# Feature turns placed three work items behind a burst, instead of right behind it, in a pairwise-interaction kernel

## The chip, the cores and the metric

The kernel runs on 1 core of one Trainium2 chip. The metric is the device time of one execution in microseconds (us), given as the median of several runs.

## The reference, cut to what matters

For each of 2048 samples, 32 embedding rows of 64 numbers are gathered, one from each table. For each of the 496 pairs of features (i < j) a bilinear form with its own 64 x 64 matrix is computed. The 32 row sums, the 496 forms and 16 dense numbers go through a small network (528 + 16 to 512 to 256 to 1).

```python
e = jnp.stack([tbl_0[ids[:, 0]], ..., tbl_31[ids[:, 31]]], axis=1)   # 2048 x 32 x 64
z = jnp.sum(x, axis=-1)
outer = jnp.einsum('bpd,pde,bpe->bp', x[:, II, :], kernels, x[:, JJ, :])
h = jnp.concatenate([z, outer, dense_ctx], axis=1)
h = jnp.maximum(h @ W_top1 + b_top1, 0.0)
h = jnp.maximum(h @ W_top2 + b_top2, 0.0)
y = h @ W_top3
```

All of it is float32.

## The kernel before, in words

The batch goes in 8 chunks of 256 samples; two chunks make a stack of 512, on which the network (the "tower") runs. Within a chunk these steps exist:

- **gather** (GpSimd, L352): four tables' rows for the 256 samples come by 8 indirect DMAs into one of three `x_rows` buffers, or, for the first two quads of a chunk, into `octet`. A quad is four features, so a chunk has 8 quads. A gather waits until the buffer's earlier quad has been turned and summed.
- **turn** (TensorE, L391): four transposes bring a quad from `x_rows` or `octet` into the PSUM bank `ps_x`; ScalarE (`copy_x`, L603) copies it to one of 12 slots of `x_sb`. "Turn 3.5" is quad 5 of chunk 3 here. A turn waits for the gather and for `ps_x` to be emptied.
- **sum z** (VectorE, L541): the row sums of that quad. It stands right behind its turn in the order.
- **unit** (TensorE, `stage1`, L439): 4 matmuls on 64 rows and 256 samples for up to 8 pairs, into a slot of `ps_t`. VectorE multiplies the result by the other feature (L569, or L565 and L566) into `product`. A chunk has 48 units, u0 to u47.
- **cross** (TensorE, `stage1_cross`, L443 to L455): the same for pairs of the first 8 features with certain rows, in batch-major form; 16 of them to a chunk, c0 to c15. VectorE multiplies (L581), then ScalarE adds up (`sum_cross`, L621 to L631) in two half sums of eight ACTIVATE each. c4 and c5 use row 10, which lies in quad 5.
- **burst** (TensorE, `stage2`, L459 to L466): 16 matmuls on 32-column tiles that add up the products of four units into `ps_z`.
- **tower steps** (`extra`, `cross turn`, `h1`, `h2`, `y`): one at a time. They use the same bank `ps_x` as the turns.

Units and crosses together are called users, since each takes one of three slots of `ps_t`. `slot_free` (L417) makes TensorE wait until VectorE is done with the user three before.

Every engine runs through one list, `ORDER`, which `whole_order` (L122) writes at build time, and takes from it the events that concern it. A burst is put into the list three users (`LAG`) behind its last unit. When `settle` (L152) puts a burst in, it also puts one other thing right behind it: a turn, if one is due by `may_turn` (L139, table `TURN_AT`), else a tower step if one is left. Bursts come every five or six users; what lies between two of them is called a run here.

A cross waits for the copy of its quad in this way (`stage1_cross`); a unit does so at the first unit of a quad:

```python
if t == 0:
    pe.wait_ge(aux_emptied, AUX[("turn", c * QUADS + m // 2)] + 1)
```

Each matmul on float32 is two records in the trace, so that a unit is x8, a cross x4 and a burst x32 there; a transpose is one record.

Of the kernel before, what the change touches and what calls it, by code (L numbers as in the profile page):

```python
# [70 lines left out]
K_ORDER = (*range(ZFULL), EXTRA_BANK, CROSS_BANK)  # L71

LAG = 3


LAST = STACKS - 1
# [13 lines left out]
def unit_row(u):  # L90
    return UNITS[u][0][0]
# [25 lines left out]
def cross_at(c, n):  # L117

    return max(quad_start(CROSS_ROWS[n // TILES] // 2), 3 * n) if c == 0 else 3 * n


def whole_order():  # L122

    order = []
    due = []
    towers = []
    turned = 0  # L130
    users = 0

    def turn():
        nonlocal turned
        order.append(("turn", turned))
        order.append(("sum z", turned))
        turned += 1

    def may_turn(c, u):  # L139

        if turned >= ALL_QUADS:
            return False
        at, q = divmod(turned, QUADS)
        if q < AHEAD:
            at, q = at - 1, q + QUADS
        return (c, u) >= (at, TURN_AT[q]) and not (c == 0 and turned < QUADS)

    def tower():
        step, s, *n = towers.pop(0)
        order.append((step, s, *n))  # L150

    def settle(c, u):  # L152
        nonlocal due
        for at, event in [d for d in due if d[0] <= users]:
            order.append(event)
            if event[0] != "burst":
                continue
            if event[1] == CHUNKS * BURSTS - 2:
                assert not towers and turned == ALL_QUADS
                order.append(("extra", LAST))  # L160
                continue
            if event[1] % (2 * BURSTS) == 2 * BURSTS - 1 and event[1] != CHUNKS * BURSTS - 1:
                towers.extend((step[0], event[1] // (2 * BURSTS), *step[1:]) for step in TOWER)
            if may_turn(c, u):
                turn()
            elif towers:
                tower()
        due = [d for d in due if d[0] > users]

    turn()  # L170
    turn()
    for c in range(CHUNKS):
        n = 0
        for u in range(NU):
            q = unit_row(u) // 2
            while turned <= c * QUADS + q:
                turn()
            order.append(("unit", c * NU + u))
            users += 1
            if u % BURST == BURST - 1:  # L180
                due.append((users + LAG, ("burst", (c * NU + u) // BURST)))
            settle(c, u)
            if c == 0 and 1 <= turned < QUADS and u >= TURN_FIRST[turned]:
                turn()
            while n < CROSS and u >= cross_at(c, n):
                while turned <= c * QUADS + CROSS_ROWS[n // TILES] // 2:
                    turn()
                order.append(("cross", c * CROSS + n))
                users += 1
                due.append((users + LAG, ("cross sum", c * CROSS + n, 0)))  # L190
                due.append((users + LAG + 1, ("cross sum", c * CROSS + n, 1)))
                n += 1
                settle(c, u)
                if c > 0 or n % 2 == 0:
                    break
        assert n == CROSS
    order.append(("h1 begin", LAST, 0))
    users += 2 * LAG
    settle(CHUNKS, 0)
    assert not towers  # L200
    return order + TAIL
# [533 lines left out]
```

## Time and profile before

| | |
|---|---|
| median of 3 runs | 857.51 us (857.47 to 857.61) |
| the profiled execution, its own time | 859.11 us |
| its span (first to last instruction) | 857.4 us |
| TensorE busy | 817.8 us, 95% of the span |
| VectorE busy | 632.2 us, 74% |
| ScalarE busy | 557.3 us, 65% |
| GpSimd busy | 484.6 us, 57% |
| mean granted TensorE clock | 0.988 |

Busy times of engines overlap. A matmul's record ends by a model, so merged TensorE rows overlap the next row by about 0.1 us; a step is best read as the distance between two starts.

### The profile page before, as it was taken

To read this page: it belongs to the slowest core of one execution; us is meant where nothing else is said; L and a number is where in the kernel's file an instruction comes from. 1 tells how busy PE (TensorE), PEld (TensorE's weight loads), DVE (VectorE), ACT (ScalarE), POOL (GpSimd) and SP (SyncE) were. 2 spreads that over 40 slices of the span, in tenths; PEclk is the share of its full clock that TensorE was granted. 3 is DMA by queue.
4 is the path that set the end of the run, shared out by engine and by line. 5 is a ranking of instruction groups with operands and counts; after the bars stand their busy time and mean duration, and the time that the engine had idled before them with its cause. 6 is when DMAs were issued, how large, how long until landed. Compare 5 with 4: busy or idle time off the path is not lost.

```text
span 857.4 us, 20852 instructions
## 1 busy us (share of the span) xinstructions
PE 817.8 (95%) x7232; PEld 495.3 (58%) x7232; DVE 632.2 (74%) x644; ACT 557.3 (65%) x4221; POOL 484.6 (57%) x518
## 2 busy tenths in 40 slices
PE   0489999999999999999999999999999999999998
PEld 0346566666666655566566655665556666655553
DVE  0358788888898677687788876877778888775550
ACT  0054898787677665577678755776667777764562
POOL 6777777777777547771477736772377745100000
PEclk9789999999999999999999999999999999999999
DMA  2456111111111001110011101110011100000000
GB/s 81 148 175 191 28 28 28 28 28 29 28 29 28 21 15 28 28 29 8 18 28 29 27 16 23 29 27 13 13 26 29 29 19 21 10 2 1 2 1 0
DMA packets 22553, 28.77 MB, mean 34 GB/s; under 512 B 10784, under 2 KB 11568, under 8 KB 22448
## 3 DMA queue, kind: packets, MB, share of 16 engines
q0 software_dynamic: 16384, 16.81, 8.7%
q1 hardware_dynamic: 6032, 10.62, 3.7%
q8 instruction: 57, 0.93, 0.5%
q14 instruction: 48, 0.39, 0.2%
q10 hardware_dynamic: 32, 0.01, 0.0%
HBM read 27.40 MB, written 0.01 MB: 32 GB/s over the span
## 4 chain that ended last, share of the span: by engine, by line
PE 92%; POOL 4%; issue 2%; ACT 1%; DMA 1%; DVE 0%; POOLq 0%; DVEq 0%
PE ps_t L439 42%; PE ps_z L466 21%; PE ps_t L455 13%; PE ps_x L482 7%; PE ps_x L398 4%; PE ps_x L495 3%; POOL x_rows L366 3%; POOL octet L366 2%; PE ps_t L482 2%; PE ps_t L495 1%; ACT cross_product L631 0%; DMA x_rows<-tbl,ids_sb 0%; PE ps_x L406 0%; DMA ids_sb<-ids 0%; PE ps_x L414 0%
## 5 line engine op out<-in xcount | busy, mean ns | idle before, releaser
L631 ACT ACTIVATE cross_product<-cross_product 128x64 f32<-128x64 f32 x2048 | 490.3, 244 | 11.5 <-DVE cross_product L581 7.7
L569 DVE TENSOR_TENSOR product<-ps_t,x_sb 128x1024 f32<-128x1024 f32 x320 | 379.8, 1216 | 153.3 <-PE ps_t L439 153.3
L366 POOL DMA_INDIRECT x_rows<-tbl,ids_sb x384 | 362.8, 945 | 207.9 <-issue 110.3
L439 PE MATMUL ps_t<-x_sb,k_sb 64*128 64x256 f32 x3072 | 390.7, 392 | 2.7 <-DVE cross_product L581 2.0
L631 ACT ACTIVATION_READ_ACCUMULATOR cross_product<-cross_product 128x1 f32 x2048 | 389.7, 190 | 0.0
L439 PEld LDWEIGHTS ps_t<-x_sb,k_sb 64*128 64x128 f32 x3072 | 284.5, 188 | 124.6 <-issue 42.0
L466 PE MATMUL ps_z<-product,selector 128*32 128x256 f32 x3072 | 186.4, 383 | 0.0
L581 DVE TENSOR_TENSOR cross_product<-ps_t,octet 128x1024 f32<-128x1024 f32 x128 | 155.2, 1213 | 6.3 <-PE ps_t L455 4.4
L466 PEld LDWEIGHTS ps_z<-product,selector 128*32 128x32 f32 x3072 | 90.2, 110 | 98.0 <-issue 46.6
L366 POOL DMA_INDIRECT octet<-tbl,ids_sb x128 | 121.1, 946 | 41.0 <-issue 38.4
L455 PE MATMUL ps_t<-kc_sb,x_sb 64*128 64x512 f32 x512 | 136.2, 611 | 0.0
L610 ACT COPY x_sb<-ps_x 128x512 f32<-128x512 f32 x64 | 37.4, 584 | 110.4 <-PE ps_x L398 110.4
L637 ACT ACTIVATE h_sb<-ps_x,columns_sb 128x512 f32<-128x512 f32 x13 | 8.9, 688 | 80.9 <-PE ps_x L482 80.9
L455 PEld LDWEIGHTS ps_t<-kc_sb,x_sb 64*128 64x128 f32 x512 | 46.9, 188 | 19.5 <-DVE product L569 12.5
L565 DVE TENSOR_TENSOR product<-ps_t,x_sb 128x512 f32<-128x512 f32 x64 | 43.5, 680 | 7.5 <-PE ps_t L439 7.5
L566 DVE TENSOR_TENSOR product<-ps_t,x_sb 128x512 f32<-128x512 f32 x64 | 43.5, 680 | 0.0
L398 PE MATMUL ps_x<-ident,x_rows 128*128 128x128 f32 x192 | 32.4, 293 | 9.9 <-DMA x_rows<-tbl,ids_sb 9.9
L398 PEld LDWEIGHTS ps_x<-ident,x_rows 128*128 128x128 f32 x192 | 20.7, 143 | 29.7 <-issue 18.3
L482 PE MATMUL ps_x<-z_sb,w_sb 128*128 128x512 f32 x78 | 37.1, 610 | 0.0
L548 DVE TENSOR_REDUCE extra_sb<-x_rows 128x8 f32<-128x512 f32 x48 | 32.3, 674 | 6.0 <-DMA x_rows<-tbl,ids_sb 6.0
L398 PE MATMUL ps_x<-ident,octet 128*128 128x128 f32 x64 | 11.4, 305 | 23.9 <-DMA octet<-tbl,ids_sb 23.9
L619 ACT COPY z_sb<-ps_z 128x256 f32<-128x256 f32 x24 | 8.8, 367 | 36.8 <-PE ps_z L466 36.8
(38 smaller groups left out, 157.0 us busy)
## 6 DMA issues: line engine op xcount, KB each, us to landing
k_sb<-kg SPq DMA_DIRECT2D x12, 512.0 KB, 4.3
x_rows<-tbl,ids_sb POOLq DMA_INDIRECT x384
octet<-tbl,ids_sb POOLq DMA_INDIRECT x128, 2.4
kc_sb<-kc SPq DMA_DIRECT2D x4, 512.0 KB, 5.6
w_sb<-w SPq DMA_DIRECT2D x1, 1280.0 KB, 10.2
w_sb<-w SPq DMA_DIRECT2D x1, 512.0 KB, 11.0
y<-y_sb ACTq DMA_DIRECT2D x16, 0.5 KB
ids_sb<-ids SPq DMA_DIRECT2D x1, 192.0 KB, 4.9
```

Of the source, the lines that this page charges most:

```text
L366: nc.gpsimd.indirect_dma_start(rows[:, t, f * D:(f + 1) * D], None, tables[4 * q + f], bass.IndirectOffsetOnAxis(ap=ids_sb[:, c // 2, n:n ...
L398: ins = pe.transpose(ps_x[:, at:at + P], rows[:, t, 2 * r * D:2 * (r + 1) * D], ident[:])
L439: ins = pe.matmul(ps_t[:, bank + side, h * CHUNK:(h + 1) * CHUNK], k_sb[rows, u, h, :], x_row(c, left // 2)[rows, :], start=True, stop=True)
L455: ins = pe.matmul(ps_t[:, bank + side, :], x_row(c, m)[rows, t * P:(t + 1) * P], kc_sb[rows, at, :], start=True, stop=True)
L466: ins = pe.matmul(ps_z[32 * n:32 * n + 32, :], selector[:, 30 - 2 * pair:62 - 2 * pair], product[:, (BURST * k + i) % PSLOTS, n, :], start ...
L482: ins = pe.matmul(bank, w1_sb[:, k, n * P:(n + 1) * P], z_tile(k, s), start=(k == tiles[0] == K_ORDER[0]), stop=(k == tiles[-1] and tiles ...
L565: dve.tensor_tensor(product[:, v % PSLOTS, 0:2, :], terms[:, 0:2, :], x_sb[:, slot, :, :], ALU.mult)
L566: ins = dve.tensor_tensor(product[:, v % PSLOTS, 2:4, :], terms[:, 2:4, :], right.to_broadcast([P, 2, CHUNK]), ALU.mult)
L569: ins = dve.tensor_tensor(product[:, v % PSLOTS, :, :], terms, right.to_broadcast([P, 4, CHUNK]), ALU.mult)
L581: dve.tensor_tensor(cross_product[:, v % CSLOTS, :, :], ps_t[:, bank:bank + 2, :], right, ALU.mult).then_inc(cross_product_ready, 1)
L610: act.copy(x_sb[:, g % XSLOTS, :, :].rearrange("p r n -> p (r n)"), ps_x[:]).then_inc(aux_emptied, 1)
L631: ins = act.activation(terms, terms, ACT.Copy, accum_out=cross_sb[:, s % 2, c % 2 * TILES + t, at:at + 1])
```

## The change

A turn that `settle` used to put right behind a burst is now put in when three further users have been issued. Tower steps stay right behind the burst. The turns that fall due in another way, in the first chunk, stay as they are.

```diff
+AMID = 3
@@ settle
         for at, event in [d for d in due if d[0] <= users]:
+            if event[0] == "due turn":
+                turn()
+                continue
             order.append(event)
@@
             if may_turn(c, u):
-                turn()
+                due.append((users + AMID, ("due turn",)))
             elif towers:
                 tower()
```

The line numbers of the changed file are 2 to 5 higher than those of the file before. 56 turns move, 1.0 to 7.7: eight in each of seven stretches as long as a chunk. Each brings its sum z and its ScalarE copy along. No instruction is added or taken away.

TensorE around turn 1.5 (L398; L403 in the changed file), from burst to burst. Before:

```order
L466 MATMUL ps_z<-product,selector 32x256 x16
L398 MATMUL ps_x<-ident,x_rows 128x128 x4
L439 MATMUL ps_t<-x_sb,k_sb 128x256 x12
L455 MATMUL ps_t<-kc_sb,x_sb 128x512 x2
L439 MATMUL ps_t<-x_sb,k_sb 128x256 x4
L466 MATMUL ps_z<-product,selector 32x256 x16
```

With the change:

```order
L471 MATMUL ps_z<-product,selector 32x256 x16
L444 MATMUL ps_t<-x_sb,k_sb 128x256 x12
L403 MATMUL ps_x<-ident,x_rows 128x128 x4
L460 MATMUL ps_t<-kc_sb,x_sb 128x512 x2
L444 MATMUL ps_t<-x_sb,k_sb 128x256 x4
L471 MATMUL ps_z<-product,selector 32x256 x16
```

The turn has moved from in front of the three units u10 to u12 to behind them, and stands now in front of c4, the cross of row 10.

ScalarE at the same place, from the copy of `z_sb` after the last burst of chunk 0 to that after the fourth of chunk 1. The copies of `x_sb` are those of turns 1.4, 1.5 and 1.6; each x8 of the ACTIVATE rows is one half sum. Before:

```order
L619 COPY z_sb<-ps_z 128x256
L610 COPY x_sb<-ps_x 128x512
L631 ACTIVATE cross_product,cross_sb<-cross_product 128x64 x48
L610 COPY x_sb<-ps_x 128x512
L631 ACTIVATE cross_product,cross_sb<-cross_product 128x64 x16
L610 COPY x_sb<-ps_x 128x512
L631 ACTIVATE cross_product,cross_sb<-cross_product 128x64 x16
L619 COPY z_sb<-ps_z 128x256
```

With the change:

```order
L624 COPY z_sb<-ps_z 128x256
L636 ACTIVATE cross_product,cross_sb<-cross_product 128x64 x16
L615 COPY x_sb<-ps_x 128x512
L636 ACTIVATE cross_product,cross_sb<-cross_product 128x64 x40
L615 COPY x_sb<-ps_x 128x512
L636 ACTIVATE cross_product,cross_sb<-cross_product 128x64 x24
L615 COPY x_sb<-ps_x 128x512
L624 COPY z_sb<-ps_z 128x256
```

The copy of turn 1.5 has moved behind one more half sum, the first of c3.

## Rows read from the trace of the kernel before

**Rows 1.** The page, part 1: busy time and share of each engine.

```profile
PE 817.8 (95%) x7232; PEld 495.3 (58%) x7232; DVE 632.2 (74%) x644; ACT 557.3 (65%) x4221; POOL 484.6 (57%) x518
```

**Rows 2.** Who waited for whom: total us, times, longest.

```profile
POOL x_rows L366 <- DVE extra_sb L548: 95.1, 14, 16.8
...
PEld ps_t L439 <- DVE product L569: 30.8, 84, 0.7
```

**Rows 3.** Timeline of TensorE around turn 1.5: start, length, instructions.

```profile
153.65 0.66 PE L398 MATMUL ps_x<-ident,x_rows 128*128 128x128 f32 x4
154.24 2.86 PE L439 MATMUL ps_t<-x_sb,k_sb 64*128 64x256 f32 x24
156.93 1.02 PE L455 MATMUL ps_t<-kc_sb,x_sb 64*128 64x512 f32 x4
157.89 1.14 PE L439 MATMUL ps_t<-x_sb,k_sb 64*128 64x256 f32 x8
158.96 1.93 PE L466 MATMUL ps_z<-product,selector 128*32 128x256 f32 x32
```

**Rows 4.** Timeline of VectorE in the same stretch.

```profile
153.98 0.68 DVE L548 TENSOR_REDUCE extra_sb<-x_rows 128x8 f32<-128x512 f32 x1
155.42 1.22 DVE L569 TENSOR_TENSOR product<-ps_t,x_sb 128x1024 f32<-128x1024 f32 x1 [0.76 <-PE ps_t L439]
156.56 0.68 DVE L565 TENSOR_TENSOR product<-ps_t,x_sb 128x512 f32<-128x512 f32 x1
157.16 0.68 DVE L566 TENSOR_TENSOR product<-ps_t,x_sb 128x512 f32<-128x512 f32 x1
```

**Rows 5.** Timeline of TensorE, the run behind turn 1.6, from its first unit to the burst.

```profile
161.41 2.00 PE L439 MATMUL ps_t<-x_sb,k_sb 64*128 64x256 f32 x16
...
166.06 0.42 PE L466 MATMUL ps_z<-product,selector 128*32 128x256 f32 x4
```

**Rows 6.** Timeline of TensorE in chunk 0: a run of only four units, no turn.

```profile
69.52 3.72 PE L439 MATMUL ps_t<-x_sb,k_sb 64*128 64x256 f32 x32
73.18 1.94 PE L466 MATMUL ps_z<-product,selector 128*32 128x256 f32 x32
```

**Rows 7.** Timeline of TensorE in chunk 0: turn 0.7 between two units.

```profile
99.86 1.14 PE L439 MATMUL ps_t<-x_sb,k_sb 64*128 64x256 f32 x8
100.92 0.66 PE L398 MATMUL ps_x<-ident,x_rows 128*128 128x128 f32 x4
101.51 1.13 PE L439 MATMUL ps_t<-x_sb,k_sb 64*128 64x256 f32 x8
102.48 1.02 PE L455 MATMUL ps_t<-kc_sb,x_sb 64*128 64x512 f32 x4
103.33 0.38 PE L439 MATMUL ps_t<-x_sb,k_sb 64*128 64x256 f32 x2
```

**Rows 8.** Timeline at turn 0.2, TensorE and ScalarE; unit u4 needs this turn.

```profile
34.98 1.11 PE L398 MATMUL ps_x<-ident,x_rows 128*128 128x128 f32 x4 [2.88 <-DMA x_rows<-tbl,ids_sb]
...
36.13 0.59 ACT L610 COPY x_sb<-ps_x 128x512 f32<-128x512 f32 x1 [9.37 <-PE ps_x L398]
...
36.82 0.80 PE L439 MATMUL ps_t<-x_sb,k_sb 64*128 64x256 f32 x2 [0.72 <-issue]
```

**Rows 9.** Timeline of ScalarE: the copy of turn 1.5.

```profile
154.34 0.59 ACT L610 COPY x_sb<-ps_x 128x512 f32<-128x512 f32 x1 [0.84 <-PE ps_x L398]
```

**Rows 10.** The page, part 5: the half sums' group (256 half sums of eight).

```profile
L631 ACT ACTIVATE cross_product<-cross_product 128x64 f32<-128x64 f32 x2048 | 490.3, 244 | 11.5 <-DVE cross_product L581 7.7
```

**Rows 11.** Timeline of TensorE: two waits in chunk 0, of 0.94 and 1.96 us.

```profile
55.26 0.66 PE L398 MATMUL ps_x<-ident,x_rows 128*128 128x128 f32 x4 [0.94 <-DMA x_rows<-tbl,ids_sb]
...
88.96 3.59 PE L439 MATMUL ps_t<-x_sb,k_sb 64*128 64x256 f32 x16 [1.96 <-DVE cross_product L581]
```

**Rows 12.** Stretches with these waits: busy of PE, PEld, DVE, ACT, POOL; granted clock; DMA.

```profile
53.50:55.50 2.00, 1.06 (x10) 0.63 (x7) 2.00 (x2) 0.00 (x0) 1.39 (x3) 1.00 0.11 23
88.90:92.20 3.30, 3.24 (x16) 2.54 (x16) 3.30 (x4) 3.30 (x30) 2.69 (x3) 0.50 0.13 30
```

## The prediction

> **What bounds the kernel now.** I read the page first: TensorE is busy 95% of the span, VectorE 74%, ScalarE 65% [rows 1]. TensorE's stream sets the end, so a change is worth what it adds to or takes from the distance between two bursts on TensorE. The table of waits comes next. TensorE's weight loads waited for VectorE's products 84 times, 30.8 us together and 0.7 us at the most [rows 2]. These are small waits, partly hidden behind matmuls still under way; they are what an order with its turns elsewhere could win. GpSimd waits for the sums z, 95.1 us in 14 waits [rows 2], so it is ahead with its gathers and not a bound. Last I read the timeline, by distances between starts.
>
> **A run as it is.** Turn 1.5 takes 154.24 - 153.65 = 0.59 us on TensorE, and the five users behind it 158.96 - 154.24 = 4.72 us [rows 3]. The reader should see two things in these. The cross in fourth place begins at 156.93 and the unit behind it at 157.89, 0.96 us later, because that unit takes the slot of the second user, whose product ends at 157.16 + 0.68 = 157.84 [rows 3, 4]. VectorE gets the first unit's result 1.18 us after that unit began (155.42) and then takes 1.14 us a product [rows 4], TensorE 0.86 us a user (103.33 - 102.48 = 0.85 [rows 7]). So VectorE falls behind within a run and catches up during the burst. The other kind of run, like that behind turn 1.6, takes 166.06 - 161.41 = 4.65 us [rows 5], with a smaller wait. The eight turns of a chunk divide evenly: quads 3, 4, 5 and 0 have runs of 4.72, quads 6, 7, 1 and 2 of 4.65. All 56 moved turns fall into runs of five users.
>
> **What a run would take without waits.** In chunk 0 a run of four units, too short for VectorE to fall behind, takes 73.18 - 69.52 = 3.66 us [rows 6]; with a fifth user at 0.86 it is 4.52. So the waits of a run cost 0.20 us or 0.13 us.
>
> **First term: the turn between users.** Rows 7 have just that, turn 0.7 between two units. The turn itself is again 101.51 - 100.92 = 0.59. The unit behind it takes 102.48 - 101.51 = 0.97, 0.11 more than 0.86. The unit in front of it takes 100.92 - 99.86 = 1.06; as the first behind a burst it would take 0.97 anyway (3.66 is two of 0.86, one of 0.97 and one of 0.97 in front of a burst), so the turn adds 0.10 to it. A turn between users therefore costs 0.59 + 0.10 + 0.11 = 0.80 us. Right behind a burst it costs 0.59: the unit that follows pays its 0.11 in either case, once. So each moved turn costs 0.21 us more.
> Against that stands the gain. With the turn behind the third user, the fourth begins some 0.8 us later, the fifth at about 4.3 us after the run's start, while the second's product ends 3.6 us after it (157.84 - 154.24). The wait is gone. Sum z, 0.68 us [rows 4], now lies between the third and the fourth product; it delays VectorE's last two products, which end about 7.6 us after the run's start, and the next run's first result comes to VectorE 5.3 + 1.87 + 1.18 = 8.4 us after it. VectorE still catches up.
> New length of a run with its turn: 4.52 + 0.80 = 5.32 us. Before: 4.72 + 0.59 = 5.31 and 4.65 + 0.59 = 5.24. Sum: 28 x 0.01 + 28 x 0.08 = **+2.5 us**. The gain and the loss nearly cancel. Rounding of 0.02 a run makes 1.1 us of doubt either way.
>
> **A rule weighed here.** What the rows charge is 0.10 into and 0.11 out of a turn among units, and nothing into a turn from a burst beyond what a unit behind a burst pays. By the Trainium skill, "TensorEngine Tiling (Array Packing)", Key Properties, a change of the tiling mode drains TensorE; units (64 rows), bursts (32 columns) and turns (the whole array) are three modes. If each change cost the same 0.105, the run would go from three changes to four, one more and not two, and take 4.52 + 0.59 + 0.105 = 5.22. The trace has 0.59 for a turn behind a burst and for one behind a unit [rows 3, 7], which speaks against that count; I keep 0.80 and take 5.22 as a rival.
>
> **Second term: turn c.5 stands right in front of its user.** c4 and c5 need quad 5. Before, three units lie between turn 1.5 and c4: 156.93 - 154.24 = 2.69 us, and the copy begins 0.69 us after the turn and takes 0.59 [rows 3, 9]. Now nothing lies between. TensorE must wait for the transposes to land, the copy and the signal back. The trace has this once: turn 0.2 and u4. There the copy begins at 36.13, takes 0.59 and the unit begins at 36.82, 0.10 us after the copy's end [rows 8]. The way up to the copy was 1.15 us, at the low clock; at the full clock it is the 0.69 of rows 3 and 9. So c4 begins 0.69 + 0.59 + 0.10 = 1.38 us behind the turn's start instead of 0.59: 0.79 us of wait, in each of chunks 1 to 7: 7 x 0.79 = **+5.5 us**.
> Bounds: a wait of 0.5 if the next loads overlap better than at turn 0.2; 1.3 if ScalarE comes late. What is queued there: the copy now stands behind the first half sum of c3. A half sum takes 490.3 / 256 = 1.92 us [rows 10]. Even begun only where the copy ended before, at 154.34 + 0.59 = 154.93, it ends at 156.85; the moved turn is in at 153.65 + 2.79 + 0.69 = 157.13 (2.79 for three users: 0.97 + 0.86 + 0.96). ScalarE is free in time, by 0.3 us. Only where it is late already, behind the stores of a `y` in chunk 4, can this cost some tenths more. The second half sum waits behind the copy, about 1 us; nobody needs it soon, ScalarE has 35% to spare.
>
> **At nothing:** the other turns. Behind quads 3, 4, 6, 7, 0, 1 and 2 the next users need older quads, and two users with a burst (3.8 us) lie before a tower step that wants `ps_x` emptied. The gathers that wait for a turn's sum z start up to 6 us later, the turns that need them 2.8 us later. The cover is GpSimd's lead, 16.8 us at most by its longest wait for sum z [rows 2]; without it each late gather would hold a turn by about 3 us.
>
> **Sum.** +2.5 + 5.5 = +8.0 us. The profiled execution took 859.11 us (span 857.4), which would become 867.1. The median of the runs was 857.51, 1.6 lower, so the forecast for the median is **865.5 us**.
>
> **Rivals.**
> - *The turn's own change costs nothing* (the faster side). If TensorE hid the 0.10 and 0.11, a run would take 4.52 + 0.59 = 5.11: -28 x 0.20 - 28 x 0.13 = -9.2, with the wait +5.5 in all -3.7: 853.8 us. It decides from a charge under about 0.11 us a turn. Turn 0.7 speaks against it with both charges visible. 4%.
> - *One charge and not two:* -28 x 0.09 - 28 x 0.02 = -3.1, +5.5: 859.9 us. 6%.
> - *c4's wait vanishes* behind work that I don't see: +2.5 alone, 860.0 us. For it: nothing but the cover that a unit's queue may give. 3%.
> - *The wait brings the clock down.* A wait of 1.96 us at 88.96 was followed by a stretch at half the clock: 0.50 from 88.9 to 92.2, where two units take 3.5 us instead of 1.7 [rows 11, 12]. Were this to follow each of seven waits, +1.8 x 7 = 12.6 more: 878 us. Against it: a wait of 0.94 us at 55.26 left the clock at 1.00 [rows 11, 12], and mine is shorter. In the Trainium skill's words ("TensorE: Matmul & The Clock Gate", Part 1) the default state is throttled and activity releases it; by that rule waits like these are what to fear. 5%.
> - *ScalarE is late at c.5.* If its half sum began only when the turn is in, each wait grows by 1.9 us: 7 x 1.9 = 13 more, 879 us. The 0.3 us of room above speaks against it. 4%.
> - That the change doesn't do what it says is excluded by the order: turn 1.5 stands in front of c4.
>
> **Chances and range.** The forecast has 78%. The least that a measurement can tell from no change is about 0.2%, 1.7 us. Faster by more: 4%. Within: 3% (the lower ends of the second and third rival). Slower: 93%. The range: the forecast's own bounds are -1.1 and 7 x -0.29 below (862.4), and +1.1 and some of 7 x 0.5 above (869). Taken down to the edge of the two rivals at 860, it is 861.0 to 869.0.
>
> **What would show it.** In the profile after: a wait of TensorE at c4 (L460) seven times, 0.7 to 1.1 us each, with ScalarE's copy (L615) ending 0.1 us ahead of it; runs with a turn 5.3 us long, users at 0.96 in front of the turn and 0.97 behind it; the weight loads' waits for products of L574 down by about half in number; clock 1.00 throughout chunks 1 to 7. It is wrong if the runs come to 5.2 or less, if c4 does not wait, or if other users than c4 wait for their quad.

## The result and the profile after

| | before | with the change |
|---|---|---|
| median | 857.56 us (4 runs, 857.47 to 859.08) | 866.38 us (4 runs, 864.88 to 866.43) |
| profiled execution | 859.11 us | 866.43 us |
| its span | 857.4 us | 864.7 us |
| ratio, with its 95% interval | | 1.0094 (1.0079 to 1.0108) |

The change makes the kernel slower, by 8.8 us in the medians. The ratio is worked out from all eight runs and is not the quotient of the two medians, which would be 1.0103. Most executions of a kernel here fall on one of two levels of time, about 1.6 us apart, with a mean granted clock of 0.992 or of 0.988 to 0.990 (the last section shows what lies behind it), so kernels are also compared level by level below: before 857.5 and 859.1, after 864.9 and 866.4, that is +7.4 and +7.3. The two profiled executions, 7.3 us apart, are both of the upper level.

The page after, part 1 (to [rows 1]); the shares have hardly moved:

```profile
PE 817.3 (95%) x7232; PEld 495.0 (57%) x7232; DVE 632.7 (73%) x644; ACT 560.4 (65%) x4221; POOL 484.0 (56%) x518
```

The table of waits after (to [rows 2]): who waited for whom, total us, times, longest.

```profile
POOL x_rows L371 <- DVE extra_sb L553: 105.6, 11, 17.7
...
PEld ps_t L444 <- DVE product L574: 6.6, 19, 0.7
...
PE ps_t L460 <- ACT x_sb L615: 5.6, 7, 1.0
```

Two things changed. The weight loads of units waited 84 times for the products of L569 (L574 now), and wait 19 times. And there is a new row: TensorE, at the matmuls of a cross, waits for ScalarE's copy of `x_sb`, seven times. GpSimd still waits for sums z, so it is still ahead.

The timeline of TensorE around turn 1.5 after (to [rows 3]): start, length, instructions, and in brackets the idle time in front.

```profile
153.49 2.86 PE L444 MATMUL ps_t<-x_sb,k_sb 64*128 64x256 f32 x24
156.28 0.66 PE L403 MATMUL ps_x<-ident,x_rows 128*128 128x128 f32 x4
157.70 1.13 PE L460 MATMUL ps_t<-kc_sb,x_sb 64*128 64x512 f32 x4 [0.77 <-ACT x_sb L615]
158.64 1.06 PE L444 MATMUL ps_t<-x_sb,k_sb 64*128 64x256 f32 x8
159.62 1.93 PE L471 MATMUL ps_z<-product,selector 128*32 128x256 f32 x32
```

ScalarE at the same place (to [rows 9]); its copy is what c4 waits for:

```profile
156.97 0.58 ACT L615 COPY x_sb<-ps_x 128x512 f32<-128x512 f32 x1 [1.02 <-PE ps_x L403]
```

The three units take 156.28 - 153.49 = 2.79 us; then the turn begins, the copy begins 0.69 us later, ends at 157.55, and c4 begins at 157.70: 1.42 us from the turn's start, where a turn alone takes 0.59. The wait costs 0.83 us. The chain of work that ended last goes over to ScalarE and back just here:

```profile
156.35 0.60 PE ps_x L403 x4
156.95 0.02 issue
156.97 0.59 ACT x_sb L615
157.56 0.14 issue
157.70 0.67 PE ps_t L460
```

VectorE at that place (to [rows 4]): sum z now stands between two products and does not hold up the next.

```profile
157.00 1.21 DVE L574 TENSOR_TENSOR product<-ps_t,x_sb 128x1024 f32<-128x1024 f32 x1
158.14 0.67 DVE L553 TENSOR_REDUCE extra_sb<-x_rows 128x8 f32<-128x512 f32 x1
158.87 1.22 DVE L586 TENSOR_TENSOR cross_product<-ps_t,octet 128x1024 f32<-128x1024 f32 x1
```

The run behind it, with turn 1.6 (to [rows 5]), has no such wait; its cross needs quad 5, which is long there:

```profile
161.49 2.00 PE L444 MATMUL ps_t<-x_sb,k_sb 64*128 64x256 f32 x16
163.32 1.02 PE L460 MATMUL ps_t<-kc_sb,x_sb 64*128 64x512 f32 x4
164.28 0.66 PE L403 MATMUL ps_x<-ident,x_rows 128*128 128x128 f32 x4
164.86 2.00 PE L444 MATMUL ps_t<-x_sb,k_sb 64*128 64x256 f32 x16
166.79 1.07 PE L471 MATMUL ps_z<-product,selector 128*32 128x256 f32 x16
```

From its first unit to the burst it takes 166.79 - 161.49 = 5.30 us with its turn, 4.65 + 0.59 = 5.24 before. In chunk 4 the wait at c4 is longer, since ScalarE's half sums come late behind the stores of `y` 0. The stores hold ScalarE from 439.3 to 440.7; the half sums then run without a break until the copy, which begins 0.96 us behind the turn's start and not 0.69:

```profile
449.32 0.66 PE L403 MATMUL ps_x<-ident,x_rows 128*128 128x128 f32 x4
450.98 1.13 PE L460 MATMUL ps_t<-kc_sb,x_sb 64*128 64x512 f32 x4 [1.00 <-ACT x_sb L615]
```

The cross begins 1.66 us behind the turn's start, a wait of 1.07 us.

### The profile page after: what moved, and what is told of

It is laid out like the page before. It is cut to its first block, busy times and chain, and to the rows that moved or that the text cites. A ratio compares the mean times of both kernels' runs of the same rounds, so it can differ in the third digit from the quotient of the medians.

```text
span 864.7 us, 20852 instructions
## 1 busy us (share of the span) xinstructions
PE 817.3 (95%) x7232; PEld 495.0 (57%) x7232; DVE 632.7 (73%) x644; ACT 560.4 (65%) x4221; POOL 484.0 (56%) x518
## 4 chain that ended last, share of the span: by engine, by line
PE 91%; POOL 4%; ACT 2%; issue 2%; DMA 0%; ACTq 0%; DVE 0%; POOLq 0%; DVEq 0%
PE ps_t L444 40%; PE ps_z L471 20%; PE ps_t L460 14%; PE ps_x L487 7%; PE ps_x L403 4%; PE ps_x L500 3%; POOL x_rows L371 3%; POOL octet L371 2%; ACT cross_product L636 2%; PE ps_t L487 1%; PE ps_t L500 1%; ACT x_sb L615 1%; DMA x_rows<-tbl,ids_sb 0%; PE ps_x L411 0%; DMA ids_sb<-ids 0%
## 5 line engine op out<-in xcount | busy, mean ns | idle before, releaser
L574 DVE TENSOR_TENSOR product<-ps_t,x_sb 128x1024 f32<-128x1024 f32 x320 | 379.7, 1216 | 158.4 <-PE ps_t L444 158.4
L444 PE MATMUL ps_t<-x_sb,k_sb 64*128 64x256 f32 x3072 | 385.1, 389 | 2.7 <-DVE cross_product L586 2.0
L460 PE MATMUL ps_t<-kc_sb,x_sb 64*128 64x512 f32 x512 | 139.2, 623 | 5.6 <-ACT x_sb L615 5.6
L403 PE MATMUL ps_x<-ident,x_rows 128*128 128x128 f32 x192 | 32.2, 291 | 12.1 <-DMA x_rows<-tbl,ids_sb 12.1
L403 PEld LDWEIGHTS ps_x<-ident,x_rows 128*128 128x128 f32 x192 | 20.5, 142 | 37.1 <-issue 23.4
L403 PE MATMUL ps_x<-ident,octet 128*128 128x128 f32 x64 | 11.4, 305 | 23.9 <-DMA octet<-tbl,ids_sb 23.9
```

The costliest lines, as they stand in the source:

```text
L403: ins = pe.transpose(ps_x[:, at:at + P], rows[:, t, 2 * r * D:2 * (r + 1) * D], ident[:])
L444: ins = pe.matmul(ps_t[:, bank + side, h * CHUNK:(h + 1) * CHUNK], k_sb[rows, u, h, :], x_row(c, left // 2)[rows, :], start=True, stop=True)
L460: ins = pe.matmul(ps_t[:, bank + side, :], x_row(c, m)[rows, t * P:(t + 1) * P], kc_sb[rows, at, :], start=True, stop=True)
L574: ins = dve.tensor_tensor(product[:, v % PSLOTS, :, :], terms, right.to_broadcast([P, 4, CHUNK]), ALU.mult)
```

## The experiments

The expectations speak of 857.5 us for the kernel before, its lower level. Beside the experiments that kernel had medians of 859.0 to 859.2 us and levels of 857.7 to 857.8 and 859.2 to 859.3. Each result is given with its own two levels, and its difference is to these, good to some 0.2 us, where no other kernel is named. The edits are cut to what matters.

### One part at a time: quad 5 and the others

Edit of `all_but_quad5` (in `only_quad5` the condition is `!= 5`):

```diff
             if may_turn(c, u):
-                due.append((users + AMID, ("due turn",)))
+                if turned % QUADS == 5:
+                    turn()
+                else:
+                    due.append((users + AMID, ("due turn",)))
```

> The change for seven of the eight quads; the turns of quad 5 stay right behind their burst. My theory (two terms: a run with its turn inside is 5.30 instead of 5.27 us, and the cross c4 waits 0.83 us for its quad): only the first term is left, 49 x 0.035 = +1.7 us, so 859.2 us against 857.5. Rival (the seven waits at c4 are a symptom and the time is lost over all moved turns, through later gathers and copies): most of +7 to +9 us stays, 864 us or more.

Measured: median 860.44 us; levels 858.9 and 860.5, so +1.2. Ratio 1.0014 (1.0005 to 1.0023). Seven eighths of the moved turns bring a sixth of the loss. The first theory holds, the rival falls.

> The change for quad 5 alone, seven turns. My theory: seven waits of TensorE at c4, six of 0.83 and one of 1.07 us, 6.1 us together, +0.2 for the seven runs: 863.7 us. Rival (the loss lies in all 56 turns): about an eighth of it, +1 us, 858.5 us.

Measured: median 865.21 us; levels 863.8 and 865.2, so +5.9 to +6.1. Ratio 1.0075 (1.0061 to 1.0089). The seven turns of quad 5 carry the loss, and 1.2 + 6.0 = 7.2 gives back nearly the whole of +7.3. The waits of this kernel show the same row as the full change:

```profile
PE ps_t L463 <- ACT x_sb L618: 5.6, 7, 1.0
```

### One user between the turn and the cross that needs it

```diff
-AMID = 3
+AMID = 2
```

> All 56 turns, but two users behind the burst instead of three, so that one unit lies between the turn of quad 5 and c4. My theory: the way from turn to c4 is 1.38 us by the copy, and 0.59 + 0.97 = 1.56 us by the work between, so c4 waits for nothing; left is 56 x 0.035 = +2.0 us: 859.5 us. Rival (turns among users cost in themselves what was lost): 864 us or more.

Measured: median 859.34 us; levels 859.0 and 860.6, so +1.3. Ratio 1.0013 (1.0004 to 1.0022). Its timeline of TensorE at turn 3.5:

```profile
344.63 0.66 PE L403 MATMUL ps_x<-ident,x_rows 128*128 128x128 f32 x4
345.21 1.13 PE L444 MATMUL ps_t<-x_sb,k_sb 64*128 64x256 f32 x8
346.18 1.02 PE L460 MATMUL ps_t<-kc_sb,x_sb 64*128 64x512 f32 x4
```

c4 begins 346.18 - 344.63 = 1.55 us after the turn, at the distance of the work between, and waits for nothing. One unit is cover enough for the copy. The same 56 turns, one user earlier, lose 1.3 us instead of 7.3: a turn among users is cheap, and what was dear was the cross right behind it.

### A turn in two pieces: what a block of transposes costs

In `half_at_burst` and `halves_in_run` (edits against the changed kernel) TensorE issues the moved turns in two blocks of two transposes; the copy is released by the second. No other engine sees a difference.

```diff
-AMID = 3
+AMID = 2
@@ settle, in half_at_burst
             if may_turn(c, u):
+                order.append(("half turn", turned))
                 due.append((users + AMID, ("due turn",)))
@@ settle, in halves_in_run
             if may_turn(c, u):
+                due.append((users + 1, ("due half",)))
                 due.append((users + AMID, ("due turn",)))
@@ turn
-                for r in range(2):
+                for r in halves:
```

> Each of the 56 turns in two halves of two transposes: the first right behind the burst, the second two users later. By the rows (0.10 into and 0.11 us out of transposes among users, nothing for transposes behind a burst) this costs what an undivided turn two users behind costs, about 859.5 us. By a count in which every change between units, bursts and transposes costs the same 0.105 us, it is one change more for each of 56 turns, +5.9 us: 865.4 us.

Measured: median 869.06 us; levels 867.7 and 869.4, so +8.6 to +8.8 on `two_users`. Ratio to before 1.0112 (1.0096 to 1.0127). Both accounts missed: mine said +0, the count of mode changes +5.9. Its timeline of TensorE at turn 3.5:

```profile
347.79 0.44 PE L411 MATMUL ps_x<-ident,x_rows 128*128 128x128 f32 x2
348.15 2.00 PE L453 MATMUL ps_t<-x_sb,k_sb 64*128 64x256 f32 x16
350.08 0.44 PE L411 MATMUL ps_x<-ident,x_rows 128*128 128x128 f32 x2
350.45 1.13 PE L453 MATMUL ps_t<-x_sb,k_sb 64*128 64x256 f32 x8
```

Two transposes take 0.36 or 0.37 us, four take 0.59: 0.11 for each transpose and 0.15 for each block. The two users between take 350.08 - 348.15 = 1.93, 0.97 and 0.96, as they do in front of an undivided turn. So the block's own 0.15 is inside the 0.59 that I had taken for the bare turn, behind a burst as among users. One block more for each turn is 56 x 0.15 = 8.4 us. The trace has 0.37 for each of the 112 blocks of two.

> Each of the 56 turns in two halves among the users: the first one user behind the burst, the second two. By the rows this pays 0.10 + 0.11 us once more for each turn than an undivided one two users behind: 56 x 0.21 = +11.8 us on 859.5, 871.3 us. If VectorE's lag or the queue hides part of the charge, it comes out under 866 us.

Measured: median 880.26 us; levels 878.8 and 880.3, +19.7 on `two_users`, more than expected. Ratio 1.0243 (1.0229 to 1.0257). Its timeline of TensorE:

```profile
351.43 1.13 PE L453 MATMUL ps_t<-x_sb,k_sb 64*128 64x256 f32 x8
352.49 0.44 PE L411 MATMUL ps_x<-ident,x_rows 128*128 128x128 f32 x2
352.86 1.13 PE L453 MATMUL ps_t<-x_sb,k_sb 64*128 64x256 f32 x8
353.92 0.44 PE L411 MATMUL ps_x<-ident,x_rows 128*128 128x128 f32 x2
354.29 1.13 PE L453 MATMUL ps_t<-x_sb,k_sb 64*128 64x256 f32 x8
```

Both units between transposes take 1.06 (352.49 - 351.43 and 353.92 - 352.86): 0.86 with 0.10 before and 0.10 after. So the 0.20 for the users is there as expected, and the 0.15 of the block comes on top: 56 x 0.35 = 19.6 us.

The new account was tested with another split, one transpose behind the burst and three two users later (against `half_at_burst`):

```diff
-                    turn(event[1], (1,) if event[1] in halved else (0, 1))
+                    turn(event[1], (1, 2, 3) if event[1] in halved else (0, 1, 2, 3))
```

> Each turn split again, now one transpose right behind the burst and three two users later. The trace of the two splits in halves says 0.37 us for two transposes and 0.59 for four: 0.11 for each and 0.15 for each block of them, behind a burst as well as behind a user. By that, one and three take 0.26 + 0.48 = 0.74 us, what two and two took: the same time as half_at_burst (869.1 us median, 867.7 to 869.5). Rival (the part per block comes from the wait or the addresses of the second half, not from a block's begin): another split takes another time, one transpose 0.18 us or less, 865 us or below.

Measured: median 868.22 us; levels 867.5 and 869.1. Ratio 1.0109 (1.0094 to 1.0125). That is within 0.3 us of the levels of `half_at_burst`, and above the rival's 865. TensorE at turn 3.5:

```profile
347.45 0.33 PE L411 MATMUL ps_x<-ident,x_rows 128*128 128x128 f32 x1
347.71 2.00 PE L453 MATMUL ps_t<-x_sb,k_sb 64*128 64x256 f32 x16
349.64 0.55 PE L411 MATMUL ps_x<-ident,x_rows 128*128 128x128 f32 x3
350.11 1.13 PE L453 MATMUL ps_t<-x_sb,k_sb 64*128 64x256 f32 x8
```

One takes 0.26 and three 0.47. The account by block holds. What the 0.15 is spent on, and at which end of a block, no run here shows.

### The opposite choice: tower steps among users, turns at the burst

The edit is against the kernel before, with `AMID = 3`:

```diff
+            if event[0] == "due tower":
+                tower()
+                continue
@@
             if may_turn(c, u):
                 turn()
             elif towers:
-                tower()
+                due.append((users + AMID, ("due tower",)))
```

> The opposite choice: turns right behind the burst as before, and the tower steps three users behind it. They fall into runs of six users, where TensorE loses 5.78 - 5.37 = 0.41 us to VectorE in each run. My theory: a step among users costs 0.21 more and takes the whole 0.41 away, so 24 runs gain 0.20 each, -4.8 us: 852.7 us, faster than both kernels. Rival (a step in mid-run costs more than it gives, since its ScalarE part or the wait for the shared bank comes too late): 857.5 us or more.

Measured: median 853.09 us; levels 853.0 and 854.4, so -4.7 to -4.9. Ratio 0.9940 (0.9926 to 0.9953). It is faster than both kernels. TensorE from a burst's end to the next burst, with a step `h1`, three users on either side:

```profile
330.46 1.14 PE L444 MATMUL ps_t<-x_sb,k_sb 64*128 64x256 f32 x8
...
333.25 2.84 PE L487 MATMUL ps_x<-z_sb,w_sb 128*128 128x512 f32 x6
...
337.74 2.00 PE L444 MATMUL ps_t<-x_sb,k_sb 64*128 64x256 f32 x16
...
340.53 1.72 PE L471 MATMUL ps_z<-product,selector 128*32 128x256 f32 x28
```

The three users in front of the step take 333.25 - 330.46 = 2.79 us and the three behind it 340.53 - 337.74 = 2.79 us, with no wait. In the kernel before, the same step stands at the burst and the six users follow in one go:

```profile
336.02 1.13 PE L439 MATMUL ps_t<-x_sb,k_sb 64*128 64x256 f32 x8
...
341.80 1.93 PE L466 MATMUL ps_z<-product,selector 128*32 128x256 f32 x32
```

They take 341.80 - 336.02 = 5.78 us, where 0.97 + 4 x 0.86 + 0.96 = 5.37 is the work. With the step inside it is 2.79 + 2.79 = 5.58. Twenty-four runs gain 0.20: 4.8 us. By the trace, the three of them with a `y` gain only 0.10; three more steps fall into runs of five and together lose 0.1.

To see that it is the wait for VectorE that goes, the step was put behind the fifth user (`AMID = 5`):

> As towers_later, but the tower steps five users behind the burst, in front of the last user of a run of six. Theory (what the step in mid-run takes away is TensorE's wait for VectorE at the fifth and the sixth user): the wait at the fifth is back, 0.04 and the 0.10 that follow it, only that at the sixth is gone; a run of six is 5.71 instead of 5.58 us, 24 x 0.13 = +3.1 us on towers_later: about 856.2 us median. Rival (any place off the burst gives the gain): 853.1 us again.

Measured: median 858.44 us; levels 857.0 and 858.5, +4.0 on `towers_later`; against before the ratio is 0.9993 (0.9984 to 1.0002), no difference. TensorE at the same step:

```profile
331.28 1.13 PE L444 MATMUL ps_t<-x_sb,k_sb 64*128 64x256 f32 x8
...
335.94 2.84 PE L487 MATMUL ps_x<-z_sb,w_sb 128*128 128x512 f32 x6
...
340.43 1.13 PE L460 MATMUL ps_t<-kc_sb,x_sb 64*128 64x512 f32 x4
341.49 1.72 PE L471 MATMUL ps_z<-product,selector 128*32 128x256 f32 x28
```

The run has (335.94 - 331.28) + (341.49 - 340.43) = 4.66 + 1.06 = 5.72 us of users, as expected; 24 x 0.13 or 0.14 makes 3.1 to 3.4 us. The lower level is 0.8 us above the 856.2 that was expected. Some 0.5 us of it shows at the end of the program, where `y` 2 now stands closer to `extra` of the last stack. ScalarE is held by the stores of `y` until 821.7 and works off two half sums before it copies `ps_x` at 825.55, and `h1 begin` waits for that copy:

```profile
826.16 1.98 PE L487 MATMUL ps_x<-z_sb,w_sb 128*128 128x512 f32 x4 [0.52 <-ACT turned_sb L619]
```

That makes 3.6 to 3.9 of the 4.0 us.

## Why the prediction held, and where a step was off

- **Size and side.** Forecast +8.0 us in the median, measured +8.8 (865.5 against 866.38). At like level it is +7.3 to +7.4. So how near the median came is a little luck: three of four runs after fell on the upper level, one of four before. And the errors of the two terms run against each other: the turns were put 1.3 us too high, the waits 0.6 too low.
- **c4 waits in chunks 1 to 7.** Seven waits, as forecast. Each was put at 0.79 us and is 0.83; the signal from the copy's end to the cross took 0.15 us and not 0.10. Chunk 4 had 1.07, within the bounds given, for the reason given. Together 6 x 0.83 + 1.07 = 6.1 us against 5.5.
- **A turn among users.** Forecast 0.80 us with what it adds to its neighbours, and 5.32 for a run. It is 5.30. `two_users` and `all_but_quad5` confirm that 49 to 56 such moves cost 1.2 to 1.3 us. Forecast was 2.5: this term was put about twice too large. The 0.02 between 5.32 and 5.30 is most of it, 55 x 0.02 = 1.1 us.
- **A claim that was wrong.** Not all 56 turns fall into runs of five. Turn 1.2 falls into one of six, behind its third user, and there the move wins 0.21 us: that run with its turn went from 123.43 to 129.80, 6.37 us, and goes from 123.49 to 129.65 now, 6.16. And turn 1.0 had a run of 4.65 before, though it is of quad 0. So the true sum is 27 x (-0.01) + 28 x 0.06 - 0.21 + 6.1 = 7.3 us, as between the two spans.
- **The gain.** The waits of the weight loads for products were to fall by about half in number; they fell by three quarters, 84 to 19 [rows 2]. Nearly nothing came of it in time, as forecast, since each run of five had only 0.13 to 0.20 us of wait to give and the turn's two neighbours took 0.21.
- **Where the 0.21 comes from.** The numbers for the neighbours (0.10 and 0.11) held. The picture behind them was incomplete: I argued that nothing is charged for transposes behind a burst. They carry 0.15 us a block there too; it cancels when a turn is moved whole. It does not when a turn is split, which is why both my expectations for splits were too low.
- **The count of mode changes** (the Trainium skill, "TensorEngine Tiling (Array Packing)", Key Properties: a change of tiling mode drains TensorE). The trace agrees that such changes cost something: 0.10 us in front of a block of transposes behind a unit, 0.11 at the first unit behind, and 0.15 in the block. That they all cost the same, as the rival has it, is not so: it gives runs of 5.22, and they are 5.30. The rival with one charge, 859.9 us, falls. That a drain is what takes the time is not shown by any run.
- **The clock.** Waits of 0.77 to 1.00 us at c4 left the granted clock at 1.00, as the wait of 0.94 us had [rows 11, 12]. The case that the rival of the clock was built on does not repeat: the same wait of 1.96 us in chunk 0 is there after the change, and the clock stays at 1.00. The rows are that wait, the stretch around it, and the stretch from the second chunk to the last burst, all after:

```profile
90.23 2.26 PE L444 MATMUL ps_t<-x_sb,k_sb 64*128 64x256 f32 x16 [1.96 <-DVE cross_product L586]
...
59.50:134.00 74.50, 72.54 (x722) 46.23 (x718) 64.72 (x64) 57.81 (x460) 56.22 (x61) 1.00 0.29 85
134.00:836.00 702.00, 696.39 (x6281) 423.44 (x6278) 551.15 (x559) 486.24 (x3693) 384.62 (x408) 1.00 0.09 21
```

## What to carry to other kernels

A piece of work can be moved to where the bounding engine waits for another, and give that wait back; but count what the piece costs its new neighbours, and what now stands right behind it and needs it. The same kind of move was worth -4.7 to -4.9 us for steps in runs of six, where the wait was 0.41 us, and +1.3 us for turns in runs of five, where it was 0.13 to 0.20; and one user of distance to the consumer decided over another 6 us. Before moving a producer later, list for each instance the first consumer and the work left between them.

## What the runs showed that I had not expected

The two levels, 1.6 us apart, go with a stretch at half the granted clock in chunk 0 that some executions have and some have not, also of the same program. The profiled execution before has one at 88.9 to 92.2 [rows 12], the one after has it elsewhere:

```profile
56.00:59.20 3.20, 3.20 (x14) 1.92 (x12) 1.22 (x1) 3.20 (x27) 2.33 (x3) 0.51 0.75 224
```

The profiled executions of all six other kernels of the upper level have one too, in the same two places. Those of `only_quad5` and `two_users`, the two of the lower level, have none; for `only_quad5`:

```profile
52.00:134.00 82.00, 79.06 (x772) 50.39 (x764) 70.35 (x70) 62.91 (x496) 61.88 (x67) 1.00 0.32 91
```

Some 3.3 us at half the clock is an estimated 1.6 to 1.7 us of work lost. What decides which executions get it is open: the wait of 1.96 us in front of the stretch at 88.9 stands in the executions without it as well. A difference of 0.2% between two medians of this kernel can be this alone.
